# Reordered SyncE transfers, one mask load per block and an earlier layer-1 norm in a two-layer chunked attention kernel

**Trace summary.** The page is one execution under the profiler, slowest core; times in us unless marked ns, Lnnn a source line. Parts: engine busy times, 40 slices in busy tenths (PEclk is TensorE's granted clock), DMA queues, the critical chain, the costliest instruction groups (busy, mean ns, idle before and its releaser), DMA issues.

```text
span 2032.3 us, 95195 instructions
## 1 busy us (share of the span) xinstructions
PE 1884.7 (93%) x40460; PEld 1601.3 (79%) x40460; DVE 1794.9 (88%) x2070; ACT 1127.8 (55%) x1596; POOL 1576.3 (78%) x872
## 2 busy tenths in 40 slices
PE   8999998989999999999999999899998999999983
PEld 6888877878778787887778878787787888878772
DVE  6899988989889898998889989898998999989886
ACT  3455545645556555555555555565565555555554
POOL 5777878778778787887787887787887878878864
PEclk9999999999999999999999999999999999999996
DMA  4555546556466465565565655554664655655553
GB/s 120 118 126 135 140 99 151 147 128 150 116 149 154 112 159 136 130 161 135 129 149 131 146 149 132 140 148 112 164 154 108 158 135 133 162 136 133 145 135 131
DMA packets 156875, 279.37 MB, mean 137 GB/s; under 512 B 57008, under 2 KB 58288, under 8 KB 156848
## 3 DMA queue, kind: packets, MB, share of 16 engines
q1 hardware_dynamic: 156848, 279.02, 55.6%
HBM read 111.16 MB, written 33.55 MB: 71 GB/s over the span
## 4 chain that ended last, share of the span: by engine, by line
PE 40%; DVE 13%; DMA 13%; issue 12%; POOL 11%; SPq 9%; ACT 2%; DVEq 0%; POOLq 0%; ACTq 0%
PE proj L328 18%; DMA softT<-soft 12%; SPq L252 7%; PE scores L435 7%; PE scores L328 7%; PE att L453 6%; DVE soft L666 5%; POOL ctx_lo L877 4%; POOL soft L887 3%; DVE total L684 2%; POOL soft L882 2%; DVE o_lo L655 2%; PE proj L338 1%; DVE top L674 1%; SPq L229 1%
## 5 line engine op out<-in xcount | busy, mean ns | idle before, releaser
L882 POOL TENSOR_TENSOR soft<-soft,top 128x1024 f32<-128x1024 f32 x256 | 490.2, 1919 | 267.3 <-DVE top L674 267.1
L887 POOL TENSOR_TENSOR soft<-soft,inv_total 128x1024 f32<-128x1024 f32 x256 | 487.2, 1917 | 54.6 <-DVE inv_total L688 54.6
L535 ACT ACTIVATE v<-proj 128x512 f32<-128x512 f32 x256 | 138.7, 593 | 433.9 <-PE att L453 432.4
L684 DVE TENSOR_REDUCE total<-soft 128x16 f32<-128x1024 f32 x256 | 311.2, 1216 | 76.8 <-ACT soft L541 76.8
L666 DVE TENSOR_TENSOR soft<-scores,key_neg 128x1024 f32<-128x1024 f32 x256 | 309.0, 1207 | 43.9 <-PE scores L435 43.4
L680 DVE STREAM_TRANSPOSE soft<-soft 128x2048 f32<-128x2048 f32 x128 | 295.3, 2307 | 58.6 <-POOL soft L887 58.6
L674 DVE TENSOR_REDUCE top<-soft 128x16 f32<-128x1024 f32 x256 | 312.3, 1220 | 8.8
L541 ACT ACTIVATE soft<-soft 128x1024 f32<-128x1024 f32 x256 | 270.3, 1056 | 60.1 <-POOL soft L882 59.2
L328 PE MATMUL proj<-ctx_hi,w_in_lo 128*128 128x512 f32 x898 | 291.2, 405 | 4.4 <-POOL ctx_lo L877 3.7
L521 ACT ACTIVATE k<-proj,bias_in 128x512 f32<-128x512 f32 x256 | 176.5, 690 | 198.1 <-PE proj L328 131.0
L328 PE MATMUL proj<-ctx_hi,w_in_hi 128*128 128x512 f32 x898 | 283.3, 397 | 0.0
(11 more groups left out here) (81 smaller groups left out, 3284.7 us busy)
## 6 DMA issues: line engine op xcount, KB each, us to landing
softT<-soft SPq DMA_DIRECT2D x1024, 128.0 KB, 4.9
mask<-mask_dram SPq DMA_DIRECT2D x128, 256.0 KB, 3.9
x_raw<-x_dram SPq DMA_DIRECT2D x64, 512.0 KB, 6.5
out_dram<-res SPq DMA_DIRECT2D x64, 512.0 KB
ctx_raw<-ctx_dram SPq DMA_DIRECT2D x63, 512.0 KB, 6.8
key_mask<-mask_dram SPq DMA_DIRECT2D x128, 64.0 KB, 3.0
res<-w_in_t_dram SPq DMA_DIRECT2D x3, 256.0 KB, 5.2
res<-w_in_t_dram SPq DMA_DIRECT2D x1, 768.0 KB, 6.6
```

What stands on the lines that cost most here:

```text
L684: nc.vector.reduce_sum(total[:, l, hf, :], per_softmax(soft[l], hf), AX.XY).then_inc(totalled, 1)
L882: nc.gpsimd.tensor_tensor(by_side(soft[l], hf), by_side(soft[l], hf), per_key(top[:, l, hf, :]), ALU.subtract).then_inc(shifted, 1)
L887: nc.gpsimd.tensor_tensor(by_side(soft[l], hf), by_side(soft[l], hf), per_key(inv_total[:, l, hf, :]), ALU.mult).then_inc(divided, 1)
```

**Timings so far.**

| what | value |
|---|---|
| time, median of 3 | 2033.47 us (2028.66 to 2039.02) |
| the profiled execution, and its span | 2034.08 us, 2032.3 us |
| PE busy | 1884.7 us (93%) |
| DVE busy | 1794.9 us (88%) |
| POOL busy | 1576.3 us (78%) |
| ACT busy | 1127.8 us (55%) |
| mean DMA rate | 137 GB/s |
| `softT` DMAs | 1024 of 128 KB, 4.9 us to landing (median) |
| mask row DMAs | 128 of 256 KB |

**Computes.**

```python
def layer(x, ctx, mask, W_in, b_in, W_out, b_out):
    q, k, v = split(ctx.T @ W_in.T + b_in)          # [N, T/64, 64, H, 32]
    scores = einsum('bnqhd,bnkhd->bnhqk', q, k) / sqrt(32)
    scores = scores + where(mask > 0, 0, -1e9)      # per key
    att = softmax(scores)
    out = (einsum('bnhqk,bnkhd->bnqhd', att, v) @ W_out.T + b_out).T * mask
    out = out + x
    return (out - mean(out, T)) * rsqrt(var(out, T) + 1e-5)
x = layer(x, ctx, mask, *layer0); x = layer(x, ctx, mask, *layer1)
```

**Modification.**

- SyncE: the next context load and the mask load, which stood ahead of the layer-0 `softT` moves of a block, now stand behind them; the context is asked for one block later in the program's count. One mask row is loaded for each block and serves both layers, from a ring of two.
- ScalarE: layer 1's normalisations stand between the projection moves of the layer-0 unit, except in the first block of a batch, where they stay at the unit's end.
- VectorE: at a batch's first block, the aggregation of layer 0 stands at the start of the layer-0 unit, and the layer-1 statistics, their aggregation and the mean and variance steps stand between the two halves of sums. Before they stood behind both.
- End of the program: another order of the last operations on VectorE and ScalarE, and ScalarE issues four of the last eight `softT` moves.

```diff
+        def move_softT(eng, u, l, chunks):
+            eng.wait_ge(transposed, u + 1)
+
+            reached(eng, att_filled, u)
+            for c in chunks:
+                for q in range(SIDES):
+                    for k in range(SIDES):
+                        src, dst = c * CHUNK + q * SQ, c * CHUNK + k * SQ
+                        eng.dma_start(softT[dst:dst + SQ, q], soft[l][src:src + SQ, k]).then_inc(softT_moved[l], 16)
...
-            def load_mask(l, i):
-                sp.dma_start(mask_bc[l][:], at(mask_rows, i).partition_broadcast(P)).then_inc(mask_loaded[l], 16)
+            def load_mask(i):
+                sp.dma_start(mask_bc[:, i % MASK_RING], at(mask_rows, i).partition_broadcast(P))\
+                  .then_inc(mask_loaded, 16)
...
+            def sp_block(r, recycled=False):
+                last = not exists(r + 1, BLOCKS)
+                move_softT(sp, 2 * r, 0, range(2))
+                if not isinstance(r, int) or r > 0:
+
+                    sp.wait_ge(w_taken, TAKEN + 4 * r - 2)
+                    load_mask(r)
+                if exists(r + 2, BLOCKS):
+
+                    sp.wait_ge(ctx_lo_ready, r + 2)
+                    load_ctx(r + 2)
 
                 reached(sp, x_added, r)
                 sp.dma_start(x_raw[:], at(x_blocks, r)).then_inc(x_loaded, 16)
@@ -260,20 +270,12 @@
 
                     sp.wait_ge(key_neg_ready, SIDES * (r + 2))
                     load_key_mask(r + 2)
-                if not exists(r + 1, BLOCKS):
+                if last:
                     store_out(r - RES_RING, norm1_done, r - RES_RING + 1)
-                move_softT(2 * r + 1, 1)
-                if norm1 and exists(r + 1, BLOCKS):
+
+                move_softT(sp, 2 * r + 1, 1, range(1) if last else range(2))
+                if recycled and not last:
                     store_out(r - RES_RING, norm1_done, r - RES_RING + 1)
-
-                sp.wait_ge(w_taken, TAKEN + 4 * r + 2)
-                load_mask(1, r)
-                if exists(r + 1, BLOCKS):
-                    load_mask(0, r + 1)
-                if exists(r + 3, BLOCKS):
-
-                    sp.wait_ge(ctx_lo_ready, r + 3)
-                    load_ctx(r + 3)
...
+            def act_unit(i, l, n=None, norm0=False, norm1=False, first=False):
                 def normalise_meanwhile(m):
+                    if l == 0 and norm1 and not first:
+                        normalise(1, i - 1 - RES_RING, n - 1, m, norm1_done)
                     if l == 1 and norm0:
                         normalise(0, i - 1 - LAG, n - 1, m, norm0_done)
...
-                if l == 0 and norm1:
+                if l == 0 and norm1 and first:
...
             store_o_hi(u - 2, 1)
-            normalise(0, i - 1 - LAG, n - 1, 0, norm0_done)
-            normalise(0, i - 1 - LAG, n - 1, 1, norm0_done)
+            for m in range(KT):
+                normalise(0, i - 1 - LAG, n - 1, m, norm0_done)
+            for m in range(KT):
+                normalise(1, i - RES_RING, n - 1, m, norm1_done)
+            store_o_hi(u - 1, 0)
             exponentials(u, 1, 0)
-            normalise(1, i - RES_RING, n - 1, 0, norm1_done)
+            normalise(0, i - LAG, n - 1, 0, norm0_done)
             exponentials(u, 1, 1)
-            normalise(1, i - RES_RING, n - 1, 1, norm1_done)
-            store_o_hi(u - 1, 0)
-            for m in range(KT):
-                normalise(0, i - LAG, n - 1, m, norm0_done)
-            store_o_hi(u, 1)
+            normalise(0, i - LAG, n - 1, 1, norm0_done)
+            move_softT(act, u, 1, range(1, 2))
 
 
 
             for i in range(BLOCKS - NB, BLOCKS - 1):
                 for m in range(KT):
                     normalise(0, i, n, m, norm0_done)
+            store_o_hi(u, 1)
...
+            def aggregate(l, n):
+                dve.wait_ge(stats_done[l], KT * BLOCKS_PER_BATCH * (n + 1))
                 dve.sem_inc(dve_waited)
-                for l in layers:
-                    for m in range(KT):
-                        a = nc.vector.bn_aggr(mean_var[l][:, m, :], stats[l][:, m, :, :].rearrange("p b s -> p (b s)"))
-                a.then_inc(aggregated, 1)
-
-                dve.wait_ge(aggregated, n + 1)
+                for m in range(KT):
+                    a = nc.vector.bn_aggr(mean_var[:, l, m, :], stats[l][:, m, :, :].rearrange("p b s -> p (b s)"))
+                a.then_inc(aggregated[l], 1)
+
+
+            def means_and_variances(n, lo, hi, batch):
+                if lo == 0:
+                    dve.wait_ge(aggregated[0], batch + 1)
+                if hi == LAYERS:
+                    dve.wait_ge(aggregated[1], batch if lo == 0 else batch + 1)
 
                 reached(dve, norm_ready, n)
-                for l in layers:
-                    nc.vector.tensor_scalar(neg_mean[:, l, :], mean_var[l][:, :, 0], -1.0, None, ALU.mult)
-                    v = nc.vector.tensor_scalar(var_eps[:, l, :], mean_var[l][:, :, 1], EPS, None, ALU.add)
-                v.then_inc(var_ready, 1)
...
+            def dve_block(i, b=None, added=None, recycled=False, done=None, layers=range(LAYERS)):
                 r = i - 1
                 before = b is not None
+
+                def layer1_statistics():
+                    dve.wait_ge(res1_added, r - LAG)
+                    statistics(1, r - LAG - 1, added)
...
+                    if l == 0 and done is not None:
+                        aggregate(0, done)
                     if exists(u - 1, UNITS):
                         transpose_soft(u - 1, 1 - l)
                     for hf in range(HALVES):
@@ -743,16 +763,18 @@
                             store_o_lo(u - 2, l, g)
                     sums(u, l, 0)
                     invert(u, l, 0)
+                    if l == 0 and done is not None:
+                        if added is not None:
+                            layer1_statistics()
+                            aggregate(1, done - 1)
+                        means_and_variances(done, 0, 1 if added is None else LAYERS, done)
                     sums(u, l, 1)
                     invert(u, l, 1)
                     if l == 1 and before:
                         dve.wait_ge(x_added, r + 1)
                         statistics(0, r, b)
-                    if l == 0 and added is not None:
-                        dve.wait_ge(res1_added, r - LAG)
-                        statistics(1, r - LAG - 1, added)
-                    if l == 0 and after is not None:
-                        after()
...
             last, u = BLOCKS - 1, UNITS - 1
             dve_block(last, NB - 2, added=NB - 3, recycled=True, layers=[0])
             transpose_soft(u - 1, 0)
+            for g in range(KT):
+                store_o_lo(u - 2, 1, g)
             for hf in range(HALVES):
                 mask_scores(u, 1, hf)
                 maxima(u, 1, hf)
             for g in range(KT):
-                store_o_lo(u - 2, 1, g)
+                store_o_lo(u - 1, 0, g)
             for hf in range(HALVES):
                 sums(u, 1, hf)
                 invert(u, 1, hf)
             dve.wait_ge(x_added, last)
             statistics(0, last - 1, NB - 2)
-            for g in range(KT):
-                store_o_lo(u - 1, 0, g)
-            transpose_soft(u, 1)
             dve.wait_ge(res1_added, last - ATT_RING)
             take_out(1, last - 1)
 
             take_out(0, last)
+            transpose_soft(u, 1)
 
             dve.wait_ge(w_taken, TAKEN + 4 * last + 2)
```

More of the change, by code:

```diff
@@ L50 @@
 ATT_RING = 8
+MASK_RING = 2
 LAG = 4
@@ L103, in build_attention @@
         o_lo = sb("o_lo", [P, KT, BLK], f32r)
-        mask0 = sb("mask0", [P, BLK])
-        mask1 = sb("mask1", [P, BLK])
-        mask_bc = [mask0, mask1]
+        mask_bc = sb("mask_bc", [P, MASK_RING, BLK])
         key_mask = sb("key_mask", [P, PAIRS, CHUNK])
@@ L112, in build_attention @@
         stats = [sb(f"stats{l}", [P, KT, BLOCKS_PER_BATCH, 6]) for l in range(LAYERS)]
-        mean_var = [sb(f"mean_var{l}", [P, KT, 2]) for l in range(LAYERS)]
+        mean_var = sb("mean_var", [P, LAYERS, KT, 2])
         var_eps = sb("var_eps", [P, LAYERS, KT])
@@ L144, in build_attention @@
         ctx_loaded, x_loaded, keymask_loaded = sem("ctx_loaded"), sem("x_loaded"), sem("keymask_loaded")
-        mask_loaded = [sem("mask0_loaded"), sem("mask1_loaded")]
+        mask_loaded = sem("mask_loaded")
         softT_moved, out_stored = [sem(f"softT{l}_moved") for l in range(LAYERS)], sem("out_stored")
@@ L166, in build_attention @@
         key_neg_ready = sem("key_neg_ready")
-        stats_done, aggregated, var_ready = sem("stats_done"), sem("aggregated"), sem("var_ready")
+        stats_done, aggregated = [[sem(f"{what}{l}") for l in range(LAYERS)] for what in ("stats_done", "aggregated")]
+        var_ready = sem("var_ready")
         last_x_added, last_norm0_done = sem("last_x_added"), sem("last_norm0_done")
@@ L297, in _ @@
```

(84 more changed lines are left out.)

**Outcome.** Change in run time: -3.3%.

The changed kernel took 1962.46 us (median of 4 runs, 1962.22 to 1967.86), the kernel before 2031.07 us on the same chip (2019.53 to 2039.02): ratio 0.9673, 95% interval 0.9622 to 0.9724, 68.6 us less. The forecast was 1980 us with a range from 1945 to 2018.

What follows compares the result with a forecast made beforehand. The prediction took a loop over several engines, with TensorE almost full, to set the time. Savings of 28 (boundary), 20 (transfers) and 5 us (end) sum to 53 us, from 2033 to 1980 us, range 1945 to 2018.

Steps and rivals of the forecast that it cites:

- The boundary: Block after a batch's end: GpSimd's variance wait falls under its first division, 2 us at each of 14 boundaries, 28 us saved.
- The transfers: Layer-0 softT moves land sooner with mask and context loads behind them; 20 us of TensorE's 48.3 us DMA waits saved.
- the halved mask traffic: One mask load per block: acts on the same DMA waits as the transfers' order, not counted again.
- The earlier normalisation of layer 1: Appears in the forecast as earlier output stores, on the same waits as the transfers, not counted again.
- The end of the program: Last softT moves issued from two engines: an estimated 5 us saved.
- The rival: Loads between both layers' moves delay layer-1 moves, net 1 us per 64 blocks: about 2070 us; slower by over 0.5%: 0.06.

**Why the prediction was right, and where its terms were off.**

The main cause of the 68.6 us is that TensorE no longer waits for the layer-0 `softT` moves. In the kernel before, two mask loads and a context load (1 MB), behind an output store, went out just ahead of these moves; the moves landed 4.9 us after issue, and in blocks 4 to 59 TensorE's matmuls waited 42.7 us for them (its weight loads ahead of layer-0 attentions were idle for 65.4 us, against 20.5 us ahead of layer 1's). After, the moves land in 2.4 us, these waits are gone, and the idle times are 20.6 and 20.5 us. With the old SyncE order and both mask loads put back, the kernel took 2009.0 us and the weight loads had 65.1 us of idle time again. The second cause is the earlier statistics at a batch's first block, worth 25 to 31 us. A kernel with all but the statistics' order changed gained 42.3 us over the kernel before on its chip, one with only that (and the new end) 24.8 us; together 67.1, and each of the two carries the new end, which costs some 5 us.

A part of the first cause comes by way of TensorE's clock, which the prediction didn't name. In the kernel before, seven stretches of 3.4 us in blocks 4 to 59 had a granted clock of 0.50 (1.2 GHz), six of them at the end of a wait of 2.0 to 2.4 us for the moves; the changed kernel has none, and its busy time there is 10.1 us less. That is the most the clock can have given of the 71.6 us gained in these blocks in the profiled executions. It isn't a cause apart from the waits: with the order and both masks put back eight such stretches were there again.

**The boundary, forecast 28 us.** The prediction said that GpSimd's wait for the variance between its two divisions would fall under the first division, and took 2 us for each boundary. The divisions' starts came closer by 2.2 us (5.8 to 3.6), and with the statistics put back behind the sums the boundary blocks were 1.8 us longer and the kernel took 1993.2 us, 31 us more. Mechanism and size were right: 28 us lies between the 25 and 31 us of the runs.

**The transfers, forecast 20 us.** The mechanism was right, the size was not: about 42 us by the kernel that keeps everything but the statistics' order, 46.5 us by the one with order and both masks put back. The step that failed is the cut from TensorE's listed 48.3 us of DMA waits to 20, on the ground that part belonged to the boundary and part would come back as waits for VectorE. The boundary's part was the transfers' all the same: 13.6 us of the waits lengthened the first blocks of a batch, and with only the statistics put back behind the sums none of them returned. Waits for VectorE did come back, but fewer: with the late statistics kept, TensorE's wait for VectorE to take out the output projection rose from 14.3 us before to 24.4, and the changed kernel's ordinary blocks take 29.2 us where blocks without a wait had taken 29.0. Against these 10 us stands TensorE's busy time, down by 6.4 us there with the clock, which the sum had left out. The idle time ahead of layer-0 attentions less that ahead of layer 1's, 65.4 - 20.5 = 44.9 us in the trace before, would have been the better size, though what came back and what the clock gave happen to cancel in part.

**What of the transfers matters.** The prediction gave the credit to the order and named the halved mask traffic only as something not to be counted again. In fact either part alone would have done: with the old order put back the kernel took 1970.3 us, with two masks loaded behind the moves 1966.6, with both 2009.0. Two masks ahead of the moves with the context behind them took 1970.3 us. One mask, the context and a late output store ahead took 1971.2 us. So there is slack. In the changed kernel the last of the eight moves lands 4.1 us ahead of the attention at the median; with the order alone put back a move landed in about 4.2 us, 1.8 us later, 1.1 us of slack were left, and TensorE waited for the moves for only 1.3 us in blocks 4 to 59. At about 5 us, with the 16 DMA engines busy for 97% to 100% at the median while the moves are issued, it waited some 36 times. The Trainium skill, "DMA: Bandwidth & Descriptors", section "Issuing engines are not separate DMA queues", says that DMAs run on the same 16 DMA engines and interleave there, whichever engine issued them. Moves that land late behind loads for other buffers, 4.9 against 2.4 us, agree with it, though SyncE issued all of these and no run here tries another engine for them. Why two masks and a context load disturb more than a store, a mask and a context load is not settled: the first kept the engines busier, 97.4% against 92.5%, and the runs don't show what makes the packets take longer.

**The earlier normalisation of layer 1.** It was counted as part of the same waits. Put back alone it changed the time to 1966.4 us, with block distances as in the changed kernel; the few microseconds between two chips are not a difference to build on. Its visible effect, GpSimd's wait for stored outputs down from 34.1 to 11.8 us, is off the critical path.

**The end of the program, forecast 5 us saved.** It has the wrong sign, and no row of the trace stood behind the 5 us. With the old end put back the kernel took 1957.5 us, 4.9 us less than the changed kernel, and the stretch from block 60 to the end shrank from 142.6 to 135.3 us. The prediction counted that two engines would issue the last moves, and did not follow VectorE's new order, in which an operation that needs the second-last attention stands ahead of the last sums: VectorE sat idle for 9.07 us there, and the last transpose began 103.0 us after the attention of block 60, instead of 94.3 with the old end.

**The rival.** It said that mask, context and x loads between the two layers' moves would delay the layer-1 moves. They didn't: these landed in 2.4 us and the idle time ahead of layer-1 attentions stayed at 20.5 us. The two sets of moves are issued some 15 us apart, and the mask and context loads went out in the first half of that.

The forecast of 53 us saved was made of 28 + 20 + 5; the runs give about 25 to 31 and 42 to 46 saved and 5 to 7 lost. The time came out nearer to 1980 us than the terms deserve: the transfers' term was less than half of what it should have been, and the end's wrong sign took back about 10 us of that. That is luck.

**What to carry to other kernels.**

Issue the transfers that the next matmul waits for ahead of prefetches whose data is needed a block later, and look at what is in flight while they run: a stretch with the DMA engines busy throughout costs time, one with a little slack may cost none. So undoing one relief of a crowded queue can show nothing; put back two before calling either harmless. When an in-order engine is given an earlier place for an operation, check when its last operand arrives; everything behind it waits too.

**What the runs showed of the hardware.**

A delay of the moves has a sharp effect only past a point. A median landing of 4.2 us with the old order alone cost 8 us in the whole kernel, one of 5.0 us cost 46.5. The crowded kernels also lost their regularity: ordinary blocks of the kernel before took from 28.9 to 31.5 us, and its runs spread over 19.5 us, while the changed kernel's blocks stayed between 29.1 and 29.3 us and its runs within 5.6 us.

A short wait of TensorE can cost more than itself. Six times between blocks 4 and 60 of the kernel before, the granted clock was at 0.50 (1.2 GHz) for 3.4 us, beginning within 1 us of the end of a wait of 2.0 to 2.4 us for the moves. Two blocks with such a stretch and no wait of their own took 29.8 and 30.0 us, where others took 29.0. A seventh stretch, and two in the kernel with the statistics behind the sums, came in first blocks of a batch, behind a wait of 1.2 us for VectorE.
